# Moving dense slots between three stages of a graph network: 84, 144 and 88 in place of 105 each

### What does this kernel compute?

```python
x = _layernorm(x + _L0_gnn_ref(...))          # attention, 8 heads
x = _layernorm(x + _L1_gnn_ref(x, ...))       # h = relu(agg(x @ W1) + b1); agg(h @ W2) + b2
x = _layernorm(x + _L2_gnn_ref(x, ...))       # graph attention, 4 heads, elu
x = _layernorm(x + _L3_gnn_ref(x, ...))       # relational, twice:
# h = relu(sum_r mean_r(x[src]) @ w_rel1[r] + x @ root1 + b1)
# out = sum_r mean_r(h[src]) @ w_rel2[r] + h @ root2 + b2
```

### Which lines change?

Three counts. `hidden_rows` takes 84 slots (0.73 a step, in place of 0.91), `output_rows` 144 (1.24 a step, in place of 0.91), `gat_messages` 88 (0.81, in place of 0.96). The three together take 316 in place of 315, so `gat_rows` takes 73 in place of 74. No operation is added or dropped.

```diff
@@ def hidden_rows(nc, io, W, D, beside):
     STEPS = T + 17
-    places = beside.take(STEPS, 105)
+    places = beside.take(STEPS, 84)
@@ def output_rows(nc, io, W, D, beside):
     STEPS = T + 18
-    places = beside.take(STEPS, 105)
+    places = beside.take(STEPS, 144)
@@ def gat_messages(nc, io, W, D, beside):
     STEPS = T + 11
-    places = beside.take(STEPS, 105)
+    places = beside.take(STEPS, 88)
```

### What did one profiled run look like?

One profiled execution on the slowest core, in us unless ns is written; L12 is line 12 of the kernel. 1 busy time (PEld: TensorE's weight loads), 2 busy tenths in 40 slices (PEclk: granted clock), 3 DMA queues, 4 the chain that ended last, 5 costly groups with the idle time before them and its releaser, 6 DMA issues. The chain is left out here.

```text
span 2303.2 us, 49559 instructions
## 1 busy us (share of the span) xinstructions
PE 2019.1 (88%) x12267; PEld 1564.9 (68%) x12267; DVE 1851.9 (80%) x5917; ACT 1400.7 (61%) x4588; POOL 1383.5 (60%) x1681
## 2 busy tenths in 40 slices
PE   4999999999778849997788997677789999799995
PEld 4887788888656649996666996466556666455553
DVE  4777899999769958885775776699868888698885
ACT  2778777777656537775666885455434444355553
POOL 2554888887256755545885762333165656478886
PEclk9999999999889969998998998899889999899997
DMA  7676787777445445655885564455433333212221
GB/s 136 225 243 214 262 263 260 265 262 254 151 169 159 154 142 179 187 169 185 245 248 172 184 192 140 129 161 181 147 99 86 85 90 87 62 54 64 66 66 37
DMA packets 289322, 372.92 MB, mean 162 GB/s; under 512 B 58598, under 2 KB 142321, under 8 KB 289044
## 3 DMA queue, kind: packets, MB, share of 16 engines
q1 hardware_dynamic: 251426, 319.08, 43.4%
q0 software_dynamic: 25088, 50.17, 7.6%
q10 hardware_dynamic: 12530, 0.50, 0.4%
HBM read 165.12 MB, written 205.75 MB: 161 GB/s over the span
## 5 line engine op out<-in xcount | busy, mean ns | idle before, releaser
L2048 DVE SCALAR_TENSOR_TENSOR phase_added<-phase_p_w,relation,phase_added 128x128 f32<-128x128 f32 x1176 | 338.0, 344 | 10.8 <-PE phase_p_w L1960 7.9
L1960 PE MATMUL phase_p_w<-w_rel,phase_rowsT 128*128 128x512 f32 (+1 forms) x588 | 254.6, 526 | 0.4 <-ACT phase_rowsT L2014 0.4
L1960 PE MATMUL phase_p_w<-w_rel2c,phase_rowsT 128*128 128x512 f32 (+1 forms) x588 | 239.6, 526 | 0.4 <-ACT phase_rowsT L2014 0.4
L262 ACT ACTIVATE phase_sq<-phase_y 128x512 f32<-128x512 f32 x294 | 181.7, 633 | 92.4 <-DVE phase_y L395 88.9
L497 POOL TENSOR_TENSOR phase_o<-phase_y,phase_r 128x512 f32<-128x512 f32 x98 | 103.3, 1054 | 215.7 <-ACT phase_r L459 109.9
L829 POOL DMA_INDIRECT phase_rows<-X,src_row x196 | 187.2, 955 | 62.4 <-PE phase_p_T L1644 39.7
L829 POOL DMA_INDIRECT phase_rows<-H,src_row x196 | 190.2, 970 | 55.0 <-issue 41.4
L325 PEld LDWEIGHTS phase_p_h<-W2c,phase_g 128*128 128x128 f32 x1568 | 197.2, 203 | 35.2 <-issue 35.2
L325 PE MATMUL phase_p_h<-W2c,phase_g 128*128 128x128 f32 x1568 | 204.5, 287 | 13.9 <-DVE phase_y L386 13.9
L332 PE MATMUL phase_p_g<-phase_x1T,W 128*128 128x512 f32 x392 | 205.7, 607 | 3.5 <-ACT phase_x1T L272 2.2
L408 POOL TENSOR_TENSOR phase_x<-phase_y,phase_r 128x512 f32<-128x512 f32 x98 | 104.6, 1067 | 173.1 <-DVE phase_r L288 172.2
(11 more groups left out here) (273 smaller groups left out, 6314.8 us busy)
## 6 DMA issues: line engine op xcount, KB each, us to landing
H<-phase_h SPq DMA_DIRECT2D x196, 256.0 KB, 3.2
X<-phase_x SPq DMA_DIRECT2D x196, 256.0 KB, 4.1
phase_same<-same_keys SPq DMA_DIRECT2D x168, 256.0 KB
phase_xT<-in_x_columns SPq DMA_DIRECT2D x98, 256.0 KB
Z<-phase_x SPq DMA_DIRECT2D x98, 256.0 KB, 2.4
phase_x<-X SPq DMA_DIRECT2D x98, 256.0 KB
out<-phase_o SPq DMA_DIRECT2D x98, 256.0 KB
H<-R SPq DMA_DIRECT2D x48, 256.0 KB, 2.5
```

What stands on the lines that cost most here:

```text
L262: act.activation(self.buf(dst, g)[:, :, :], self.buf(src, g)[:, :, :], ACT.Square).then_inc(self.S[dst], 1)
L1960: nc.tensor.matmul(p_w[(PARTS * (t % UNROLL) + n) % BANKS][:, 0:b - a, :], rowsT[v][:, :], w[:, a:b, :], start=True, stop=True).then_inc(s ...
L2048: nc.vector.scalar_tensor_tensor(out=added[v][r % 2][:, :], in0=p_w[(PARTS * (t % UNROLL) + n) % BANKS][:, r % RG, :], scalar=plane(D["rel ...
```

### What were the times without the change?

| | before |
|---|---|
| median of 3 (us) | 2306.49 (2306.41 to 2308.03) |
| profiled execution: time, span (us) | 2305.1, 2303.2 |
| mean granted clock of TensorE | 0.953 |
| busy: PE, DVE, ACT, POOL | 88%, 80%, 61%, 60% |

### What was expected?

TensorE was taken to bound the first row stage and messages; POOL, dense chain and DMA were close limits in the output stage. Gains of 27.5 us against 21 paid gave -6.5 us, so 2300 us, range 2287 to 2314.

### What happened to the run time?

The kernel needs nearly the same time, 0.38% more.

The changed kernel took 2318.12 us (median of 8, 2314.07 to 2322.87) beside 2309.3 us for the kernel before (median of 8, 2306.41 to 2313.55): a ratio of 1.0038, 95% interval 1.0025 to 1.0051. The profiled execution took 2320.52 us, its span is 2318.7 us.

A forecast was written before the change was run, and what follows sets the result against it.

The forecast's parts named there:

- PE bounds the first row stage and the messages: First row stage and messages: TensorE (PE) is the limit, busy 50.00 of 50 us at full clock in both.
- a slot taken there gives 0.67 us in the steady steps: Steady steps: 18 slots fewer in the first row stage give 12 us, 15 fewer in the messages 10 us.
- the ends of those stages give 1.19 us a slot, 5 us in all: Ends of first row stage and messages: dense work alone at 4.75 us a group; 3 and 2 slots fewer give 5 us.
- the output stage's end grows by 7 us: Output stage's tail: 6 more slots of dense work running alone cost 7 us.
- POOL has 4.6 us of waiting left in 100 and goes from 1.49 to only 1.51 us a tile: Output stage, steady steps: POOL has 4.6 us of waiting left; its added products raise a tile to only 1.51 us.
- the steady steps grow by 14 us in all, to 1.63 us a tile: Output stage, 98 steady steps with 33 more slots: three close limits, so 1.63 us taken per tile, 14 us more.
- The chain: Dense work, one group's y4 to the next: 4.75 us a group, asking 1.48 us a step in the output stage.
- strongest way to the other side: Output stage: dense chain stretches to about 6 us a group beside tiles, stage pays 43 us, 2322 us; slower had chance 0.24.
- DMA throughput, the rival: Output stage: DMA share rises from 0.80 to above 0.9, one of three close limits; no chance of its own given.

### Why was the prediction wrong?

The output stage took 31 us more, where 21 were forecast, and the two stages that gave slots away gave back 19 us (9.6 and 9.7), where 27 were. So the kernel became 8.8 us slower in the medians (ratio 1.0038), where 6.5 us faster was forecast. Below, the steady steps of a stage are those from its first gather to its last, and its end is what follows.

**The main cause.** In the output stage GpSimd (POOL) already issued its gathers without a wait, and the dense work holds them up besides once it has 1.24 slots a step. The steady steps grew by 20.3 us: 7.6 are POOL's own added work, mainly eight more products (30 in place of 22, at 1.05 us), and 12.7 are waits that POOL did not have before, for PE and for DVE, which the dense work has delayed. POOL's steady steps in each kernel, in us (busy time of 98 gathers; products; idle time, and the part of it beyond the 0.30 us after a gather and the 0.16 us after a product that are always there):

| | steady steps | gathers | products | idle | beyond the usual gaps |
|---|---|---|---|---|---|
| before, 105 slots | 145.1 | 95.6 | 22: 23.2 | 27.4 | 0.5 |
| 126 slots | 149.9 | 96.8 | 26: 27.4 | 26.8 | 0.3 |
| changed kernel, 144 slots | 165.4 | 95.7 | 30: 31.5 | 39.2 | 13.2 |
| 144, separate bank | 163.0 | 94.9 | 30: 31.6 | 37.5 | 11.5 |
| 144, later square root | 157.4 | 96.8 | 30: 31.5 | 30.2 | 4.3 |
| 144, both | 157.2 | 98.2 | 30: 31.5 | 28.6 | 2.7 |
| 144, shorter stores | 160.7 | 95.4 | 30: 31.5 | 34.8 | 8.8 |

With a separate PSUM bank and a later square root, which take two waits out of the dense work at the same slots, the whole stage fell from 202.0 to 188.6 us and the kernel to a ratio of 0.9996. The stage then cost 17.7 us more than before, less than the 21 of the forecast.

The price of a slot is not even: raising the stage from 105 to 126 slots cost it 11.4 us (0.54 us a slot), raising it further to 144 cost 19.8 us (1.10 us a slot). A slot taken from the first row stage gave 0.46 us (9.6 us for 21), one taken from the messages 0.57 us (238.3 to 228.6 us for 17, means of three profiles with each count). The first exchange is about even, and a kernel that made only that one (84, 126, 105) measured a ratio of 0.9999; the second loses.

**That PE bounds the first row stage and the messages: right for their steady steps.** PE stayed at 49.57 and 50.00 of 50 us there after the change.

**That a slot taken there gives 0.67 us in the steady steps: right for the messages, too high for the first row stage.** From first to last gather the messages shortened by 10.6 us (10 forecast) and the first row stage by 9.3 (12 forecast).

**That the ends of those stages give 1.19 us a slot, 5 us in all: wrong.** The first row stage's end went from 35.9 to 35.6 us, the part from the last gather of the messages to the end of the edge weights from 72.9 to 72.4. The rate was read at the end of the output stage, where dense work is alone. In the first row stage tile work with lags up to 13 steps fills 13 of the last 17 steps, and those run at 2.1 us a step, hardly off the 1.97 of the steady part: the dense chain does not pace them. Nor does PE's work: PE was busy 28.4 of the last 36.0 us before and 26.3 of the last 35.5 after, so what it no longer had to do turned into idle time.

**That the output stage's end grows by 7 us: too small.** It grew by 10.9. Six more slots at 1.19 us are the 7; the rest was not taken apart.

**That POOL has 4.6 us of waiting left in 100 and goes from 1.49 to only 1.51 us a tile: wrong.** This is a misread row. The 4.6 us are 15 intervals of 0.31 us, the gap that stands between two gathers anyway, so there was nothing to absorb the added products. The 1.51 us leave those gaps out, while the 1.49 us contain them. Set beside its like, POOL's own work in the steady steps went from 144.6 to 152.2 us, 7.6 us in place of the 2 of the forecast.

**That the steady steps grow by 14 us in all, to 1.63 us a tile: too small.** They grew by 20.3, to 1.705 us. The 12 us that the forecast had beyond POOL's 2 were a choice for three limits close together and not worked out, so that they come near the 12.7 us of new waits is luck. The chain was put in at 4.75 us a group, measured where it ran alone, which asks for 1.48 us a step and so seemed to fit beside a tile. Beside tiles a group took 5.5 us (165.4 us over 97 tiles, 3.22 steps a group). With this term, the 4 us at the stage's end and the 4 us that the ends of the other two stages did not give, the forecast gain became a loss. The forecast's own strongest way to the other side, a dense chain stretched to 6 us a group and a time of 2322 us, was this kind of mechanism with a larger size.

**What the chain really was.** The forecast, and the first theory after the result, named one recurrence: two products share a PSUM bank, so the hT product of a group waits for y4 of the one before. A separate bank alone changed the kernel by 2 us (2316.01 us), not told apart from nothing, and left the stage's end at 35.7 us. The other recurrence runs through ScalarE's queue: the square root of one group stands ahead of the relu of a later one and waits for a sum that DVE makes only behind y4. ScalarE idled 8.6 us for it in 100 us in the changed kernel, and the tile's own copy behind it was late as well: with the bank apart PE waited 15.3 us in 100 for that copy, 3.1 before. Moving the square root one slot later took the steady steps from 165.4 to 157.4 us. The page "PSUM — Partial Sum Buffer" of the Trainium skill, section "Engine vs sequencer instructions", says that the queues of ScalarE, VectorE and GpSimdE "are strict FIFO"; the trace agrees: with the bank apart ScalarE stood 1.07 us in front of the square root, until 1243.44 us, while the hT product, which its next instruction reads, was done at 1242.55.

**DMA throughput, the rival.** The forecast had the share of the DMA engines above 0.9 in the output stage; it was 0.83 and 0.87, and looked like a limit all the same. But PE's wait for gathers fell from 24.1 to 2.2 us in 100 us. With both waits taken away the engines moved 278 and 286 GB/s where they had moved 260 and 275. And with a quarter of the dense traffic left out (three rows in four of the stored output) the steady steps were 4.7 us shorter in one profile and the kernel still measured 1.0037.

**What stays open.** No run took POOL's extra products away; their part is read from the rows. How the wait on ScalarE and that on the bank share the rise at the stage's end is known only in so far as both have to go (35.0, 35.7, 36.6 and 29.8 us with neither cut, the bank, the square root, both). The kernel before was not run with both cut. Why the first row stage gave 0.52 us a slot in its steady steps instead of 0.67, and why it takes 3 to 4.5 us more with the later square root, was not tried.

### What carries over to other kernels?

Before moving background work into a stage because its engines are only 80% busy, find the background work's own cycle from one item to the next and the engine that already issues without waits: the room is what is left beside those, not 100% less the busy share. Look for every such cycle, through queues as well as through buffers: an instruction that waits for a late result holds all that stand behind it on its engine, and when two cycles have nearly the same length (4.75 and 4.27 us here), cutting one shows next to nothing. And when costing an engine that paces a stage, set its own work before against its own work after, with the gaps between its instructions in both. A wait that a profile names may be no longer than the gap that is there anyway (0.31 and 0.30 us here): look at single intervals before counting the sum as room.

### What did the runs show that was not expected?

Cutting the longer of two ties is almost invisible. At the stage's end it took the period from 4.75 to 4.27 us a group, but only where little else ran: with the separate bank the last six hT products started at 1222.65, 1226.39, 1231.34, 1237.63, 1241.53 and 1245.80 us, 23.2 us from first to last against 24.2 in the changed kernel, and from the last one to the end of the stage it was 7.8 us against 5.9. So the end took 35.7 us against 35.0, and only with the second cut did it fall, to 3.24 us a group and 29.8 us. And a stage can be slower with every engine less than full: at 60 tiles in 100 us PE was busy 85%, DVE 79%, ACT 70% and POOL 77%. POOL's 77% is nearer to its limit than it looks: before the change it was busy 82% of 100 us and had no room, because the gaps between its instructions are not counted as busy.
